# Work behind the attention as items in banks of a ring, the second image finished by halves of its queries

## The edit

The sums, spreads and projections become items (`sum`, `spr`, `proj`) like the others, made by `make` and taken by `take`. `BESIDE` lists the items that stand beside a key tile of the last head group, as (half, tile); `BEHIND` those between the attention and pass 0; `FIRST_PASS` those in the steps of pass 0. The banks of the first two lists are chosen as the longest unused of banks 2 to 5 (then 2 to 7). The second image's sums, reciprocals and spreads are split by halves of its queries, so there are three reciprocals in place of two. ScalarE takes its items of `BESIDE` between the exponentials. The memory plan changes: the tents of even passes lie outside the stacks of the last head group, which now have a place of their own.

```diff
+FIRST_PASS = ([("spr", 1, 1, 0), ("spr", 1, 1, 1)], [("far", 0, 0), ("far", 0, 1), ("proj", 1, 1)], [])
...
-FIRST = [("conv", 0, 0), ("conv", 0, 1), ("y", 0, 0, 0), ("y", 0, 0, 1), ("yc", 0, 0), ("y", 0, 1, 0), ("y", 0, 1, 1),
-         ("far", 0, 0), ("far", 0, 1), ("py", 0, 0), ("px", 0, 0), ("py", 0, 1), ("px", 0, 1), ("py", 0, 2), ("px", 0, 2)]
-IN_STEP = 2
-POST_CUTS = (3, 4, 5, 7, 9, 10, 11)
+BESIDE = {
+    (0, 5): [("sum", 0, 0)],
+    (0, 7): [("spr", 0, 0, 0), ("spr", 0, 0, 1)],
+    (1, 0): [("spr", 0, 1, 0), ("spr", 0, 1, 1)],
+    (1, 1): [("proj", 0, 0), ("proj", 0, 1)],
+    (1, 2): [("sum", 1, 0)],
+    (1, 3): [("conv", 0, 0)],
+    (1, 4): [("conv", 0, 1)],
+    (1, 5): [("spr", 1, 0, 0), ("spr", 1, 0, 1)],
+    (1, 6): [("y", 0, 0, 0), ("y", 0, 0, 1), ("py", 0, 0)],
+    (1, 7): [("px", 0, 0)]}
+BEHIND = [("py", 0, 1), ("px", 0, 1), ("y", 0, 1, 0), ("y", 0, 1, 1),
+          ("py", 0, 2), ("px", 0, 2), ("yc", 0, 0), ("proj", 1, 0), ("sum", 1, 1)]
...
+            for g in range(GROUPS - 1):
+                attend(g, range(2 * UNITS))
             act.wait_ge(place_ready, 1)
-            take(FIRST)
+            for n in range(2 * KT):
+                attend(GROUPS - 1, range(n * GROUP, (n + 1) * GROUP))
+                take(BESIDE.get((n // KT, n % KT), ()))
+            take_o(2 * GROUPS - 1)
+            take(BEHIND)
...
+                    if kind == "sum":
+                        rows = slice(0, 128) if t == 0 else slice(64 * item[2], 64 * item[2] + 64)
+                        nc.vector.reciprocal(recip[rows, t, :], src[rows, :]).then_inc(work_dve, 1)
...
-            take(FIRST[:IN_STEP])
...
+            take(FIRST)
+            cut_tents(("py", 0, 0))
+            cut_tents(("px", 0, 0))
+            cut_tents(("py", 0, 1))
+            take(BEHIND[:3])
+            cut_tents(("px", 0, 1))
+            cut_tents(("py", 0, 2))
+            take(BEHIND[3:7])
+            cut_tents(("px", 0, 2))
             sample(0, 0)
             sample(0, 1)
+            take(BEHIND[7:])
...
+                    if kind == "sum":
+                        places = range(4) if t == 0 else (2 * item[2], 2 * item[2] + 1)
+                        pe.wait_ge(o_taken, 4 * t + (6 if t == 0 else 5 + item[2]))
...
+                    elif kind == "spr":
+                        half, g = item[2:]
+                        pe.wait_ge(work_dve, TURN["sum", t, half if t else 0])
+                        rows = slice(64 * half, 64 * half + 64)
+                        mm = nc.tensor.matmul(into, spread[rows, 2 * half + g, :], recip[rows, t, :], start=True, stop=True)
```

More of the change, by code:

```diff
@@ L77 @@
 O_BANK = 6
-SUMS_BANK = (2, 0)
-SPREAD_BANK = (3, 4, 5, 2, 1, 0, 1, 0)
-PROJ_BANK = (3, 4, 1, 0)
+TAIL_BANKS, END_BANKS = (2, 3, 4, 5), (2, 3, 4, 5, 6, 7)
 STEP = 16
@@ L96, in cols_of @@
     return max(0, COLS * c - REACH[g]), min(SIDE, COLS * (c + 1) + REACH[g])
+FIRST_PASS = ([("spr", 1, 1, 0), ("spr", 1, 1, 1)], [("far", 0, 0), ("far", 0, 1), ("proj", 1, 1)], [])
 def chunk(t, r):
     items = []
+    if t == 0 and r < 3:
+        items += FIRST_PASS[r]
     if r + 2 < KT:
@@ L118, in chunk @@
     return items
-FIRST = [("conv", 0, 0), ("conv", 0, 1), ("y", 0, 0, 0), ("y", 0, 0, 1), ("yc", 0, 0), ("y", 0, 1, 0), ("y", 0, 1, 1),
-         ("far", 0, 0), ("far", 0, 1), ("py", 0, 0), ("px", 0, 0), ("py", 0, 1), ("px", 0, 1), ("py", 0, 2), ("px", 0, 2)]
-IN_STEP = 2
-POST_CUTS = (3, 4, 5, 7, 9, 10, 11)
+BESIDE = {
[11 more added lines that the diff above has]
+          ("py", 0, 2), ("px", 0, 2), ("yc", 0, 0), ("proj", 1, 0), ("sum", 1, 1)]
+FIRST = [item for place in sorted(BESIDE) for item in BESIDE[place]]
 CHUNKS = {(t, r): chunk(t, r) for t in range(PASSES) for r in range(KT)}
 LATE = [("gn", PASSES - 1, 0), ("gn", PASSES - 1, 1)]
-WORK = FIRST + [item for t in range(PASSES) for r in range(KT) for item in CHUNKS[t, r]] + LATE
+WORK = FIRST + BEHIND + [item for t in range(PASSES) for r in range(KT) for item in CHUNKS[t, r]] + LATE
 PLACE = {item: n for n, item in enumerate(WORK)}
@@ L140, in ring_places @@
 def ring_places():
-    bank_of, freed_by, user, at = {}, {}, {}, 0
-    for item in WORK:
+    bank_of, freed_by, user, at, used = {}, {}, {}, 0, {}
+    for n_item, item in enumerate(WORK):
         wide = 2 if item[0] in ("px", "py") else 1
-        if at + wide > RING:
-            at = 0
-        bank_of[item] = FIRST_BANK + at
-        freed_by[item] = {}
[L149 to L154, removed]
+        if n_item < len(FIRST) + len(BEHIND):
+            banks = TAIL_BANKS if n_item < len(FIRST) else END_BANKS
+            places = [bank for bank in banks if wide == 1 or bank % 2 == 0]
+            first = min(places, key=lambda bank: max(used.get(bank + n, -1 if bank < 6 else len(FIRST) - 2)
+                                                     for n in range(wide)))
+        else:
+            if at + wide > RING:
+                at = 0
+            first = FIRST_BANK + at
+            at = (at + wide) % RING
+        bank_of[item] = first
+        freed_by[item] = {}
+        for bank in range(first, first + wide):
+            if bank in user:
+                engine = emptied_by(user[bank])
+                freed_by[item][engine] = max(TURN[user[bank]], freed_by[item].get(engine, 0))
+            user[bank] = item
+            used[bank] = n_item
     return bank_of, freed_by
 BANK, FREED_BY = ring_places()
+ON_BANK_2 = [item for item in WORK if BANK[item] == 2]
 def layer_batch(t):
@@ L249, in program @@
         TX_WORDS = TX_AT[2] + PIX
+        LATE_AT = 22 * PIX
         arena = sb("arena", [128, 35 * PIX])
@@ L260, in program @@
         s_ring = carve(S_RING * S_SLOT)
[L261 to L264, removed]
+        ty_at, tx_at = [0, 0], [0, 0]
+        for n in range(2):
+            ty_at[n] = at[0]
+            carve(TY_WORDS)
+            tx_at[n] = at[0]
+            carve(TX_WORDS)
+            if n == 0:
+                carve(LATE_AT - at[0])
         accs = (acc0[:, :], carve(PIX))
@@ L273, in program @@
         at[0] = 0
-        q_stack = carve(GROUPS * GROUP * PIX // 2).bitcast(BF16)
-        k_stack = carve(GROUPS * GROUP * PIX // 2).bitcast(BF16)
+        early_q = carve((GROUPS - 1) * GROUP * PIX // 2).bitcast(BF16)
+        early_k = carve((GROUPS - 1) * GROUP * PIX // 2).bitcast(BF16)
         v_all = carve(BATCH * KT * HEADS * 32).rearrange("p (b t h e) -> p b t h e", b=BATCH, t=KT, h=HEADS)
         bv_sb = acc0[:, 0:CH]
+        parts = carve(4 * 3 * PIX // 2).bitcast(BF16).rearrange("p (u s n) -> p u s n", u=4, s=3)
+        late_q = carve(GROUP * PIX // 2).bitcast(BF16)
+        late_k = carve(GROUP * PIX // 2).bitcast(BF16)
+        q_stack, k_stack = [[early[:, g * GROUP * PIX:(g + 1) * GROUP * PIX] for g in range(GROUPS - 1)] + [last]
+                            for early, last in ((early_q, late_q), (early_k, late_k))]
         v_grp = carve(KT * GROUP * 32).rearrange("p (t j e) -> p t j e", t=KT, j=GROUP)
@@ L334, in ty_at_tile @@
         def ty_at_tile(t, g, r):
-            return ty_at + t % 2 * TY_WORDS + TY_AT[g] + r * SPAN_R[g] * WIDE_C[g]
+            return ty_at[t % 2] + TY_AT[g] + r * SPAN_R[g] * WIDE_C[g]
         def ty_rows(t, g, r):
@@ L344, in tx_cols @@
         def tx_cols(t, g, c):
-            start = tx_at + t % 2 * TX_WORDS + TX_AT[g]
+            start = tx_at[t % 2] + TX_AT[g]
             if g == 2:
@@ L367, in col_tile, with head_cols @@
             return image[:, :, c * COLS:(c + 1) * COLS].rearrange("p (r s) w -> p r s w", s=ROWS)
-        def head_cols(g, j, start, n):
-            return bass.ds(g * (GROUP * PIX) + (j * PIX + start), n)
+        def head_cols(j, start, n):
+            return slice(j * PIX + start, j * PIX + start + n)
         def interior(b):
@@ L402, in load_stack @@
             engine.wait_ge(rows_out[op][g], len(A_PARTS) * STEP)
-            engine.dma_start((q_stack, k_stack)[op][0:STACK, g * GROUP * PIX:(g + 1) * GROUP * PIX],
+            engine.dma_start((q_stack, k_stack)[op][g][0:STACK, :],
                              (q_rows, k_rows)[op][g].rearrange("s (d h) n -> (s d) (h n)", h=GROUP)
@@ L436, in _ @@
             sp.dma_start(qkb_sb[:, :], qk_bias).then_inc(bias_in, STEP)
-            sp.wait_ge(consts_set, 4)
-            sp.dma_start(k_stack[MAXROW:MAXROW + 2, :].rearrange("s (h n) -> s h n", n=PIX),
-                         ones2[:, :].unsqueeze(1).to_broadcast([2, GROUPS * GROUP, PIX])).then_inc(ones_in, STEP)
+            sp.wait_ge(consts_set, 5)
+            for rows in (early_k, late_k):
+                sp.dma_start(rows[MAXROW:MAXROW + 2, :].rearrange("s (h n) -> s h n", n=PIX),
+                             ones2[:, :].unsqueeze(1).to_broadcast([2, rows.shape[1] // PIX, PIX])).then_inc(ones_in, STEP)
             stack_up(sp, 0, 0)
@@ L453, in rows_to_stack @@
                 sp.wait_ge(maxT_out, 4 * STEP * (s + 1))
```

(139 more changed lines are left out.)

5 lines of the change are left out of this document (1 added, 4 removed).

## What the kernel has to compute

```python
# x: (2, 128, 32, 32), 8 heads of 16 channels, 1024 pixels
h = group_norm(x); q, k, v = split(qkv_w @ h + qkv_b)
x = x + proj_w @ (softmax(q k^T / 4) v) + proj_b            # attention
residual = x
for layer in (1, 2):                                        # deformable 3x3 convolution
    tm, tr = conv2d(out, w_tm), conv2d(out, w_tr)           # out = x in layer 1
    dy, dx = build_offset(tm, tr)                           # one offset per tap and pixel
    sampled = bilinear_sample(out, hh - 1 + ki + dy, ww - 1 + kj + dx)
    out = einsum('nckhw,ock->nohw', sampled, w_dc)
    out = group_norm(out)                                   # relu after layer 1
return relu(out + residual)
```

## The kernel as it stood

| | |
|---|---|
| median of 3 runs | 490.76 us |
| profiled execution | 487.01 us, its span 485.2 us |
| mean granted TensorE clock | 0.932 |
| TensorE (PE) busy | 421.3 us, 87% |
| VectorE (DVE) busy | 339.4 us, 70% |
| ScalarE (ACT) busy | 232.9 us, 48% |
| GpSimd (POOL) busy | 58.4 us, 12% |
| chain that ended last | PE 65%, DVE 18%, ACT 8%, DMA 5% |

### Its profile

One profiled execution on the slowest core, in us unless ns is written; L12 is line 12 of the kernel. 1 busy time (PEld: TensorE's weight loads), 2 busy tenths in 40 slices (PEclk: granted clock), 3 DMA queues, 4 the chain that ended last, 5 costly groups with the idle time before them and its releaser, 6 DMA issues.

```text
span 485.2 us, 7840 instructions
## 1 busy us (share of the span) xinstructions
PE 421.3 (87%) x3038; PEld 179.3 (37%) x3038; DVE 339.4 (70%) x477; ACT 232.9 (48%) x460; POOL 58.4 (12%) x114
## 2 busy tenths in 40 slices
PE   0757899998999999998997669989998999998990
PEld 0341012221122222222233255556655664565770
DVE  7677998886988899753346763767775686567723
ACT  1211058876787888786431921391318321840211
POOL 5130050540000000440000500000100000000000
PEclk9975579998999999999999859999999999998996
DMA  4299445770110000002000000000000000000101
GB/s 129 44 253 265 91 94 168 179 235 16 49 18 3 1 3 1 2 5 96 0 1 0 2 0 1 1 1 1 2 1 1 2 1 1 1 1 1 45 1 48
DMA packets 9562, 21.43 MB, mean 44 GB/s; under 512 B 3385, under 2 KB 5113, under 8 KB 8498
## 3 DMA queue, kind: packets, MB, share of 16 engines
q1 hardware_dynamic: 5650, 9.51, 7.7%
q0 software_dynamic: 2256, 7.57, 5.5%
q10 hardware_dynamic: 1616, 3.81, 2.7%
HBM read 13.41 MB, written 7.41 MB: 43 GB/s over the span
## 4 chain that ended last, share of the span: by engine, by line
PE 65%; DVE 18%; ACT 8%; DMA 5%; issue 2%; ACTq 1%; SPq 0%; DVEq 0%
PE ps L1342 15%; PE ps L1265 12%; DVE mx L810 11%; PE ps L1165 10%; PE ps L1176 9%; PE ps L1151 5%; PE ps L1250 4%; ACT arena L668 4%; DMA max_rows<-mxT 2%; PE ps L1273 2%; ACT arena L672 2%; PE ps L1231 2%; DMA arena<-k_rows 2%; DVE acc L851 1%; PE ps L1282 1%
## 5 line engine op out<-in xcount | busy, mean ns | idle before, releaser
L640 ACT ACTIVATE arena<-ps 128x512 f32<-128x512 f32 x256 | 137.8, 598 | 71.0 <-PE ps L1165 70.3
L810 DVE TENSOR_REDUCE mx<-ps 128x1 f32<-128x1024 f32 x128 | 149.7, 1217 | 22.3 <-PE ps L1158 19.3
L1342 PE MATMUL ps<-arena 128*128 128x140 f32 (+9 forms) x576 | 81.0, 296 | 6.7 <-DVE arena L988 6.7
L1165 PE MATMUL ps<-arena 98*128 98x512 bf16 x256 | 79.8, 395 | 5.8 <-ACT arena L640 3.2
L658 ACT COPY arena<-ps 128x512 f32<-128x512 f32 x32 | 18.7, 584 | 122.2 <-PE ps L1265 122.2
L1342 PEld LDWEIGHTS ps<-arena 128*128 128x128 f32 x576 | 70.3, 197 | 13.8 <-DVE arena L988 8.1
L1176 PE MATMUL ps<-arena 128*32 128x512 f32 x512 | 68.1, 604 | 0.1
L1265 PE MATMUL ps<-wdc_sb,flat 128*32 128x256 f32 x1024 | 64.5, 392 | 0.0
L1151 PE MATMUL ps<-arena 64*128 64x512 bf16 x128 | 47.9, 429 | 8.5 <-DVE mx L810 4.9
L1165 PEld LDWEIGHTS ps<-arena 98*128 98x128 bf16 x256 | 16.2, 98 | 80.0 <-ACT arena L640 64.8
L905 DVE COPY arena<-ps 128x512 f32<-128x512 f32 x32 | 22.1, 690 | 27.8 <-PE ps L1265 27.7
(11 more groups left out here) (139 smaller groups left out, 346.0 us busy)
## 6 DMA issues: line engine op xcount, KB each, us to landing
q_rows<-arena SPq DMA_DIRECT2D x12, 128.0 KB, 4.5
k_rows<-arena ACTq DMA_DIRECT2D x12, 128.0 KB, 5.2
arena<-q_rows SPq DMA_DIRECT2D x2, 768.0 KB, 5.7
arena<-k_rows ACTq DMA_DIRECT2D x2, 768.0 KB, 9.3
q_rows<-arena POOLq DMA_DIRECT2D x12, 128.0 KB, 3.5
arena<-q_rows POOLq DMA_DIRECT2D x2, 768.0 KB, 5.7
k_rows<-arena POOLq DMA_DIRECT2D x12, 128.0 KB, 4.8
arena<-k_rows POOLq DMA_DIRECT2D x2, 768.0 KB, 5.7
```

What stands on the lines that cost most here:

```text
L640: nc.scalar.activation(probs[:, u % PBUF, :], ps[:, SCORE_BANKS[(g * 2 * UNITS + u) % len(SCORE_BANKS)], :], ACT.Exp, scale=float(HD) ** - ...
L810: nc.vector.reduce_max(mx[:, i:i + 1], ps[:, buf:buf + 2, :], AX.XY).then_inc(max_taken, 1)
L1165: nc.tensor.matmul(ps[:, SCORE_BANKS[n % len(SCORE_BANKS)], :], k_stack[0:STACK + 2, head_cols(g, j, kt * 128, 128)], q_stack[0:STACK + 2, ...
L1342: last = nc.tensor.matmul(image[:, lo - ACC_BASE[k]:hi - ACC_BASE[k], a:z], weights, s, start=False, stop=False)
```

## Expected

Prediction: ScalarE, building tents, holds the end behind the last head group; -7 us there, +4.7 us matmuls and +3 us reciprocal in pass 0, less about 2 us clock dip, gives -1 to -3 us: 488 us, range 481 to 494.

## On the chip

New time over old: 1.0085, so slower.

The changed kernel took 492.53 us (median of 20 runs, 490.56 to 499.98) and the kernel before 491.0 us (484.72 to 494.97, 20 runs). The ratio is 1.0085, with a 95% interval of 1.0059 to 1.0111: slower by a little under 1%, clear of the noise. The profiled execution of the changed kernel has a span of 489.2 us against 485.2 us. In the lines of the changed kernel L1354 accumulates samples, L1259 makes `y`, L1299 spreads the reciprocals, L1303 projects, L695 and L699 write tents, L907 is the reciprocal, L669 the exponential, L1187 the scores.

A forecast was written before the change was run, and what follows sets the result against it.

The forecast's parts named there:

- the sum: Across last head group and pass 0: -7 + 4.7 + 3, less about 2 us, given as -1 to -3 us.
- 7 us won ahead of the first accumulation: Behind the last head group: tents moved forward and no TensorE stand before the first reciprocal; first accumulation 7 us earlier.
- 4.7 us of matmuls moved into pass 0: First steps of pass 0: two spreads, half a projection and checks, formerly under or before tents, add about 4.7 us.
- 2 to 4 us for the late reciprocal: Pass 0: spreads wait for a third reciprocal behind the first two samples; 2 to 4 us TensorE idle, partly hidden.
- 2 us off for a shorter stretch of low clock: Around the first accumulation: a shorter clock dip takes about 2 us off the loss.
- The way to a slower kernel that it named: Held exponentials and late reciprocal cost full length, clock falls twice: near 496 us, within 2%; no separate chance given.

The follow-up runs named there:

- both repairs: Changed kernel with ScalarE's tap-constant wait just ahead of its first tent and the last half's reciprocal where VectorE waits for tents: 483.91 us, ratio 0.9894.
- the place wait late: Changed kernel with ScalarE's wait for the tap constants moved to just ahead of its first tent: 490.36 us, ratio 1.0024 to the kernel before.
- all seven executions of the table: One profiled execution each of the kernel before, the changed kernel and five follow-up kernels; ends 278.6 to 293.9 us after the V copy's start.
- the early wait: Kernel before with only ScalarE's wait for the tap constants moved ahead of the last head group: 495.04 us, ratio 1.0123.
- the early reciprocal alone: Changed kernel with the last half's sums and reciprocal put ahead of the second tent's cut, where VectorE waits for ScalarE: 492.62 us, ratio 1.0034.

## Review

### Why the prediction was wrong

The prediction was a small gain, 488 us; the kernel became slower by 0.85% (ratio 1.0085, interval 1.0059 to 1.0111; medians 492.53 us against 491.0 us). That 492.53 us still lies between the 481 and 494 us held possible is luck: a loss of 6 us, described next, stood nowhere in the sum. The sum also came out wrong on paper. Its terms, 7 us won ahead of the first accumulation, 4.7 us of matmuls moved into pass 0, 2 to 4 us for the late reciprocal and 2 us off for a shorter stretch of low clock, add up to between 2.3 and 0.3 us of gain, not 3 to 1, and 488 us is 2.8 us under the 490.76 us of the kernel before then known. The way to a slower kernel that it named, held exponentials, a late reciprocal at full length and two falls of the clock, did not have the wait either.

**The main cause is a wait that the sum did not have.** To write tents between the exponentials of the last head group, the change lets ScalarE wait for GpSimd's tap constants ahead of that group, where before it waited behind the attention. GpSimd starts on them only after its last copy of V and needs until 201.7 us, so ScalarE stands 6.08 us and TensorE 4.24 us, and TensorE's next matmuls run at the low clock (0.50 from 202 to 208 us). The last of the row maxima, which VectorE takes early in that group, then start 17.4 us after that V copy, not 11.3. Put into the kernel before, this one line made it 1.23% slower (495.04 us against 490.27 us). With the line moved to the first tent, and all else of the change kept, the changed kernel took 490.36 us against 490.27 us (ratio 1.0024, interval 0.9972 to 1.0075), and its trace reaches every later point about 6 us sooner. The prediction followed the items in the lists and the ends of the engines' queues, but not the wait that moved with them; it had no term for the start of the last head group. The diff shows the line; the producer is the chain of small operations on GpSimd, lines 574 to 585 of the changed kernel.

**The gain behind the attention was sized right.** The prediction said that the first accumulation would come 7 us earlier, by tents moved under the attention and by TensorE no longer standing before a reciprocal. With the new wait out of the way it came at 77.3 us after the V copy against 83.9 us: 6.6 us. With the wait in, only 0.8 us of it is left (83.1). The reasons were right only in part: with both repairs and the moved matmuls put back ahead of pass 0 the first accumulation came at 81.3 us, so 4.5 us of the gain come from having moved those matmuls out of the way.

**The moved matmuls were priced about right.** The prediction charged 4.7 us of them to pass 0. With both repairs, the stretch from the first accumulation to the second image's offset convolution takes 18.6 us (95.4 - 76.8); with these matmuls put back ahead of pass 0 it takes 14.2 us (95.5 - 81.3), 4.4 us less. But the first accumulation is then 4.5 us later, and the convolution starts at the same point. So by the trace they cost TensorE their length in either place; by time (ratios 0.9894 and 0.9851, intervals 0.9848 to 0.9939 and 0.9796 to 0.9906) the two places can't be told apart.

**The wait for the late reciprocal was seen, and the clock behind it had the wrong sign.** The third reciprocal stands on VectorE behind the first samples, and the spreads wait for it: 1.91 us of idle TensorE in the changed kernel, 3.86 us with the place wait late, where the prediction had 2 to 4. But the sum took 2 us off for a shorter stretch of low clock behind the first accumulation, and that did not come. In the kernel before the low clock cost pass 0 about 3.2 us (first accumulations 4.42 us and `y` matmuls 3.06 us, against 2.38 and 1.86 us at the full clock). In the changed kernel it cost about 5.5 us (accumulations 4.32 against 2.38 us, spreads 3.75 against 1.91, `y` 3.57 against 1.86): 2.3 us more, not 2 us less. In all, from first accumulation to convolution the changed kernel takes 26.1 us and the kernel before 17.5; 4.4 us of matmuls, 1.9 us of idle and 2.3 us of low clock account for these 8.6 us. With the place wait late it takes 25.5 us, and with the reciprocal also moved to where VectorE waits for tents 18.6 us. So the reciprocal's place costs 6.9 us there: 3.86 us of idle, and 3.1 us because spreads and `y` run at half the clock behind it (3.75 and 3.10 us, against 1.91 and 1.86 us).

Over the 8 us from the first accumulation on the granted clock was 0.50 in the changed kernel and 0.58 in the kernel before, and over the next 10 us 0.76 and 1.00. It stayed at 1.00 only where the reciprocal had been moved. 0.50 is the lower of the engine's two levels, 1.2 GHz of 2.4, and TensorE had been idle 1.69 us ahead of the first accumulation and 1.91 us ahead of the spreads. The Trainium skill, "TensorE: Matmul & The Clock Gate", Part 1, says that the default state is throttled and activity releases it; the 4.24 us gap ahead of the last head group's scores agrees, as the granted clock was 0.50 for 6 us behind it.

By time the two losses can't be ranked. With only the place wait repaired the ratio to the kernel before was 1.0024 (0.9972 to 1.0075), with only the reciprocal moved 1.0034 (0.9979 to 1.009). The wait is called the main cause because the sum had nothing for it and because it alone makes the kernel before 1.23% slower.

With both repairs the same change is a gain: 483.91 us against 490.55 us, ratio 0.9894 (0.9848 to 0.9939). So neither the items beside the attention nor the new memory plan, which both repairs keep, cause the loss; one wait line and one reciprocal's place did.

### What to carry to other kernels

When work is moved forward in an in-order queue, list every wait that its engine passes on the way, and ask for each when its producer finishes; a wait that was free behind a long stage can stop that stage at the front, so it goes just ahead of the first instruction that needs it. Put a long operation of a second engine where that engine is idle for another reason, not behind the work that starts the next stage. When two executions differ ahead of the change, count from a common event, not from the start of the span.

### What the runs showed of the hardware

Half the partitions do not shorten a reciprocal: 64x512 took 3355 ns and 128x512 took 3356 ns, so a split by partitions adds a whole reciprocal. The Trainium skill, "VectorE: DVE Perf Modes", in the section on why `tensor_reduce` can't reduce along the partition axis, describes each partition lane as an independent pipeline that streams along the free dimension, and these rows agree.

Behind the same idle gap the granted clock fell in some executions and not in others. In all seven executions of the table TensorE waits 1.37 us for samples ahead of one late accumulation (at 438.25 us in the kernel before, 443.97 us in the changed one). Just behind it the clock went to 0.50 in the kernel before, in the kernel before with the early wait, with the early reciprocal alone (from 440 to about 446.9 us) and with both repairs. It stayed at 1.00 in the changed kernel, with the place wait late alone, and with both repairs and the matmuls put back. Behind another gap, of about 0.83 us, it fell with the early reciprocal alone (0.50 from about 337.6 to 341.1 us) and in none of the others. These two falls make the 0.89 of that run's stretches from 337.02 to 352.02 us and from 427.02 to 457.02 us, in the part of the run in which the 6.5 us won in pass 0 shrank to 1.2 us. As the gaps are the same in all seven, one execution does not show that the edit caused the falls; what decides whether the clock falls stays open.
